# First attention on three F32R passes and row tiles, with x streamed through DRAM

## The diff under test

Every operand of the projections and outputs is split into a high and a low F32R part, and a product is the sum of three F32R matmuls (high by high, high by low, low by high). The scores do the same with each head's 32 rows as a row tile of TensorE, four heads into four banks, so the stacked copies go. Outputs of a batch, and the transposes and first projections of the next, are issued inside the 16 score steps, one or two a step; `num` and `den` have one bank each instead of two. x comes through a ring of three batches, the sums go to DRAM as `x1`, and the first FFN loads `X` from there ahead of its expert weights.

```diff
+        w_h = sb("a_w_h", [P, 4, CC, C], F32R)
+        w_l = sb("a_w_l", [P, 4, CC, C], F32R)
+        xt = sb("a_xt", [P, X_RING * ST, C])
+        yt = sb("a_yt", [P, ST, C])
...
-        q3 = ctx.enter_context(nc.sbuf_tensor("a_q3", [3 * HD, RING_HEADS, SEQ], F32R))
-        k3 = ctx.enter_context(nc.sbuf_tensor("a_k3", [3 * HD, RING_HEADS, SEQ], F32R))
+        xh = sb("a_xh", [P, CC, SEQ], F32R)
+        xl = sb("a_xl", [P, CC, SEQ], F32R)
+
+        q_h, q_l, k_h, k_l = (sb(f"a_{n}", [P, 2, SEQ], F32R) for n in ("q_h", "q_l", "k_h", "k_l"))
...
-        sc = ps("a_sc", [P, 2, SEQ])
-        num = ps("a_num", [P, 2, SEQ])
-        den = ps("a_den", [P, 2, SEQ])
+        sc = ps("a_sc", [P, 4, SEQ])
+        num = ps("a_num", [P, SEQ])
+        den = ps("a_den", [P, SEQ])
...
+        TURN = [("q", 1), ("k", 1), ("o", 0), ("o", 1), ("q", 2), ("k", 2), ("o", 2), ("o", 3), ("q", 3), ("k", 3),
+                ("x", 0), ("x", 1), ("x", 2), ("x", 3), ("q", 0), ("k", 0), ("v", 0), ("v", 1), ("v", 2), ("v", 3)]
+        OPENING = TURN[10:]
+        PER_TURN = len(TURN)
+
+        AT_STEP = [[n] for n in range(16)] + [[16, 17], [18, 19]]
...
+            load_x(0)
+            for k, (stage, src) in enumerate(((w[:, 0, :, :], wq), (w[:, 1, :, :], wk), (w[:, 2, :, :], wv), (v[:], wo))):
+                sp.dma_start(stage, src.rearrange("(c p) o -> p c o", p=P)).then_inc(w_loaded[k], 16)
+            for b in range(1, X_RING):
+                sp.wait_ge(x_loaded, 16 * b)
+                load_x(b)
             for b in range(BATCHES):
-                if b >= 1:
-                    sp.wait_ge(x_loaded, 16 * b)
-                sp.dma_start(X[:, ST * b:ST * (b + 1), :],
-                             x_dram.rearrange("(t p) c -> p t c", p=P)[:, ST * b:ST * (b + 1), :]).then_inc(x_loaded, 16)
-                if b == 0:
-                    for dst, src in ((w_q, wq), (w_k, wk), (w_v, wv), (w_o, wo)):
-                        sp.dma_start(dst[:], src.rearrange("(c p) o -> p c o", p=P)).then_inc(w_loaded, 16)
+
+                at = (b + 1, 6) if b + 1 < BATCHES else (b, 12)
+                for k in range(2):
+                    sp.wait_ge(pj_taken[k], earlier_on_bank(at[0], at[1] + k) + 1)
+                sp.dma_start(x1.rearrange("(t p) c -> p t c", p=P)[:, ST * b:ST * (b + 1), :], yt[:])\
+                    .then_inc(y_stored, 16)
+                if b + X_RING < BATCHES:
+
+                    sp.wait_ge(y_stored, 16 * (b + 1))
+                    sp.wait_ge(x_loaded, 16 * (b + X_RING))
+                    load_x(b + X_RING)
...
+            def thrice(out, lh, ll, rh, rl, start, stop):
+                pe.matmul(out, lh, rh, start=start, stop=False)
+                pe.matmul(out, lh, rl, start=False, stop=False)
+                return pe.matmul(out, ll, rh, start=False, stop=stop)
+
+            def weight(k, c, at=slice(None)):
+                return w_h[:, k, c, at], w_l[:, k, c, at]
+
+            def fill(what, bank, chunks=range(CC)):
+
+                kind, j = what
+                cols = slice(P * j, P * (j + 1))
                 for c in range(CC):
-                    if not first:
-                        bank_free(12 + c, b - 1)
-                    elif c >= 2:
-                        pe.wait_ge(pj_taken[c % 2], 1)
-                    for i in range(ST):
-                        ins = pe.transpose(pj[:, c % 2, P * i:P * (i + 1)], xn[:, i, P * c:P * (c + 1)], ident[:])
-                    ins.then_inc(pj_full, 1)
-
-            def project(n, b, chunks=range(CC)):
-
-                if 0 in chunks:
-                    bank_free(n, b)
-                kind, j = USES[n]
-                for c in chunks:
-                    if kind in "qk":
-                        ins = pe.matmul(pj[:, n % 2, :], (w_q if kind == "q" else w_k)[:, c, P * j:P * (j + 1)],
-                                        xnT[:, c, :], start=(c == 0), stop=(c == CC - 1))
+                    first, last = c == 0, c == CC - 1
+                    if kind == "x":
+                        ins = pe.transpose(pj[:, bank, P * c:P * (c + 1)], xn[:, c, cols], ident[:])
+                    elif kind in "qk":
+                        ins = thrice(pj[:, bank, :], *weight(Q if kind == "q" else K, c, cols),
+                                     xh[:, c, :], xl[:, c, :], first, last)
+                    elif kind == "v":
+                        ins = thrice(pj[:, bank, :], xh[:, c, cols], xl[:, c, cols], *weight(V, c), first, last)
                     else:
-                        ins = pe.matmul(pj[:, n % 2, :], xnT[:, c, P * j:P * (j + 1)], w_v[:, c, :],
-                                        start=(c == 0), stop=(c == CC - 1))
-                if CC - 1 in chunks:
-                    ins.then_inc(pj_full, 1)
-
-            def scores(s, b, heads):
-
+                        ins = thrice(pj[:, bank, :], at_h[:, c, cols], at_l[:, c, cols], *weight(O, c), first, last)
+                ins.then_inc(pj_full, 1)
...
+            def scores(s, b):
...
+                if not (isinstance(b, int) and b == 0 and s == 0):
+                    pe.wait_ge(sc_taken, b * (4 * N_STEP) + 4 * s)
+                for k_part, q_part, first, last in ((k_h, q_h, True, False), (k_h, q_l, False, False),
+                                                    (k_l, q_h, False, True)):
+                    for r in range(4):
+                        rows = slice(HD * r, HD * (r + 1))
+                        ins = pe.matmul(sc[:, r, P * kc:SEQ], k_part[rows, quad % 2, P * kc:P * (kc + 1)],
+                                        q_part[rows, quad % 2, P * kc:SEQ], start=first, stop=last)
+                ins.then_inc(sc_full, 1)
...
+                        scores(s, b)
+                    for n in AT_STEP[s]:
+                        if not skipped(b, n, last):
+                            operands_ready(TURN[n], b)
+                            pe.wait_ge(pj_taken[n % 2], earlier_on_bank(b, n))
+                            fill(TURN[n], n % 2)
                     if s >= 2:
-                        numerators(s - 2, b)
-                    if s < N_STEP:
-                        scores(s, b, (2, 3))
-                    if projecting:
-                        project(7 + s // 2, b, (s % 2 * 2 + 1,))
-                    if s >= 2:
-                        denominators(s - 2)
-                if not last:
-                    transposes(b + 1, False)
-                outputs(b, 12 if last else 16)
-
-            transposes(0, True)
-            pe.wait_ge(w_loaded, 64)
-            batch(0, False)
-            with pe.Fori(1, BATCHES - 1) as b:
-                batch(b, False)
-            batch(BATCHES - 1, True)
+                        if s == 2:
+
+                            n = len(OPENING) if isinstance(b, int) and b == 0 else None
+                            for k in range(2):
+                                pe.wait_ge(pj_taken[k], n // 2 if n else b * (PER_TURN // 2) + 3)
+                        values(s - 2, b)
...
+            def split_weight(k, stage):
+                act.wait_ge(w_loaded[k], 16)
+                nc.scalar.copy(w_h[:, k, :, :], stage).then_inc(w_high, 1)
...
+                out = xh[:, j, :] if kind == "x" else (q_h if kind == "q" else k_h)[:, j % 2, :]
+                nc.scalar.copy(out, pj[:, bank, :]).then_inc(high_ready, 1)
...
+            def take_numerator(quad, b):
+                act.wait_ge(pv_done, b * N_STEP + ST * (quad + 1))
+                if not (isinstance(b, int) and b == 0 and quad == 0):
+                    act.wait_ge(at_ready, b * QUADS + quad)
+                nc.scalar.copy(attn[:], num[:]).then_inc(num_taken, 1)
+
+            def attn_high(quad, b):
+                act.wait_ge(attn_ready, b * QUADS + quad + 1)
+                nc.scalar.copy(at_h[:, quad, :], attn[:]).then_inc(at_high, 1)
...
+                elif kind == "o":
+                    dve.wait_ge(pj_full, n + 1)
+                    if j == 0 and isinstance(b, int):
+                        dve.wait_ge(y_stored, b * 16)
+                    dve.tensor_tensor(yt[:, j, :], x_tile(b, j), pj[:, bank, :], ALU.add).then_inc(pj_taken[bank], 1)
+                else:
+                    high_part, low_part = {"x": (xh, xl), "q": (q_h, q_l), "k": (k_h, k_l)}[kind]
+                    at = j if kind == "x" else j % 2
+                    dve.wait_ge(high_ready, high + 1)
+                    dve.tensor_tensor(low_part[:, at, :], pj[:, bank, :], high_part[:, at, :].bitcast(F32),
+                                      ALU.subtract).then_inc(pj_taken[bank], 1)
+
...
-            def take_parts(n, b):
...
-                dve.tensor_scalar(high[:, m % 2, :].bitcast(U32), pj[:, n % 2, :].bitcast(U32), 0xFFFFF000, None,
-                                  ALU.bitwise_and).then_inc(high_ready, 1)
-                dve.wait_ge(high_ready, b * N_QK + m + 1)
```

(274 more changed lines are left out.)

116 lines of the change are left out of this document (26 added, 90 removed).

## The program it belongs to

```python
def _L0_attn_ref(x, Wq, Wk, Wv, Wo):     # x: (8, 512, 512), layernormed
    q, k, v = (proj(Wq), proj(Wk), proj(Wv))
    scores = jnp.einsum('bhqd,bhkd->bhqk', q, k) * scale
    w = jnp.where(causal, jax.nn.relu(scores - ATTN_THRESHOLD), 0.0)
    w = w / (jnp.sum(w, axis=-1, keepdims=True) + EPS)
    out = jnp.einsum('bhqk,bhkd->bhqd', w, v).swapaxes(1, 2).reshape(B, T, C)
    return jnp.einsum('btc,oc->bto', out, Wo)
...
x = x + _L0_attn_ref(_layernorm(x), Wq, Wk, Wv, Wo)
x = x + _L0_ffn_ref(_layernorm(x), ...)    # 8 experts, top 2, and a shared one
x = x + _L1_attn_ref(_layernorm(x), ...)
x = x + _L1_ffn_ref(_layernorm(x), ...)    # 64 experts, top 6, and a shared one
```

## Baseline

| | us |
|---|---|
| Median of 3 runs | 3099.75 (3091.93 to 3108.12) |
| Span of the profiled execution | 3110.6 |
| TensorE matmul busy | 2740.2 (88%) |
| VectorE busy | 1593.6 (51%) |
| ScalarE busy | 811.2 (26%) |
| GpSimd busy | 848.4 (27%) |

### Profiler output for the unedited kernel

One profiled execution on the slowest core, in us unless ns is written; L12 is line 12 of the kernel. 1 busy time (PEld: TensorE's weight loads), 2 busy tenths in 40 slices (PEclk: granted clock), 3 DMA queues, 4 the chain that ended last, 5 costly groups with the idle time before them and its releaser, 6 DMA issues. The chain is left out here.

```text
span 3110.6 us, 34808 instructions
## 1 busy us (share of the span) xinstructions
PE 2740.2 (88%) x10129; PEld 1352.0 (43%) x10130; DVE 1593.6 (51%) x3246; ACT 811.2 (26%) x1544; POOL 848.4 (27%) x1222
## 2 busy tenths in 40 slices
PE   7999999999889999599999798989958998388886
PEld 3433344334434554244444343434424444266664
DVE  6677666775422322122222399999886666022221
ACT  4456544664311111011111121121202221011110
POOL 1111111110012121123323332332002777444443
PEclk9999999999889999799999899989978888699998
DMA  4000000000411101042232311110004111299996
GB/s 162 1 1 0 0 0 0 0 0 0 138 57 14 27 14 14 27 156 91 88 94 88 105 41 34 34 34 20 1 20 122 56 59 44 73 259 254 260 260 165
DMA packets 108324, 218.76 MB, mean 70 GB/s; under 512 B 25696, under 2 KB 35040, under 8 KB 108256
## 3 DMA queue, kind: packets, MB, share of 16 engines
q10 hardware_dynamic: 34368, 89.67, 9.4%
q0 software_dynamic: 32640, 62.60, 8.5%
q1 hardware_dynamic: 41248, 65.67, 6.9%
HBM read 159.23 MB, written 58.64 MB: 70 GB/s over the span
## 5 line engine op out<-in xcount | busy, mean ns | idle before, releaser
L1228 PE MATMUL d_qkv_p<-w_p,d_xnT 128*128 128x512 f32 x768 | 346.8, 596 | 3.2 <-ACT d_xnT L1287 3.2
L341 ACT ACTIVATE a_w<-a_sc,a_shift 128x256 f32<-128x256 f32 (+3 forms) x512 | 242.2, 524 | 138.4 <-PE a_sc L226 133.3
L1000 PE MATMUL c_up<-w,c_xgT 128*128 x576 | 274.3, 599 | 1.6 <-ACT c_xgT L1026 1.6
L639 PE MATMUL b_up<-b_xnT,w_p 128*128 128x512 f32 x512 | 242.7, 637 | 14.0 <-DVE b_hT L846 14.0
L1624 POOL DMA_INDIRECT table<-e_token_now,e_slot_now x192 | 207.2, 1079 | 62.1 <-issue 62.1
L172 POOL TENSOR_TENSOR a_carrier<-a_eps 128x1 f32<-128x1 f32 x128 | 28.5, 222 | 699.1 <-ACT a_w L341 699.1
L1228 PEld LDWEIGHTS d_qkv_p<-w_p,d_xnT 128*128 128x128 f32 x768 | 142.1, 191 | 160.0 <-issue 156.3
L1245 PE MATMUL d_op<-d_wo,d_aoT 128*128 128x512 f32 x256 | 135.1, 677 | 66.7 <-ACT d_aoT L1305 66.7
L226 PE MATMUL a_sc<-a_q,a_k 96*128 96x256 f32 (+3 forms) x512 | 168.7, 394 | 9.5 <-ACT a_k L322 6.2
L639 PEld LDWEIGHTS b_up<-b_xnT,w_p 128*128 128x128 f32 x512 | 104.1, 206 | 146.4 <-issue 129.8
L226 PEld LDWEIGHTS a_sc<-a_q,a_k 96*128 96x128 f32 x512 | 84.2, 192 | 174.5 <-ACT a_w L341 123.6
(11 more groups left out here) (264 smaller groups left out, 4674.7 us busy)
## 6 DMA issues: line engine op xcount, KB each, us to landing
wg_ring<-in_w_gate_dram ACTq DMA_DIRECT2D x60, 384.0 KB, 4.9
wu_ring<-in_w_up_dram ACTq DMA_DIRECT2D x60, 384.0 KB, 6.2
wd_ring<-in_w_down_dram ACTq DMA_DIRECT2D x60, 384.0 KB, 7.2
expert_rows<-c_y ACTq DMA_DIRECT2D x72, 256.0 KB, 2.0
X<-in_x_dram SPq DMA_DIRECT2D x8, 1024.0 KB, 5.1
rows<-b_xn SPq DMA_DIRECT2D x8, 1024.0 KB, 6.5
rows<-e_xn SPq DMA_DIRECT2D x8, 1024.0 KB
out_dram<-X SPq DMA_DIRECT2D x8, 1024.0 KB, 4.3
```

Source lines behind the costliest of these rows:

```text
L341: nc.scalar.activation(w[:, s % 3, r, P * kc:SEQ], sc[:, r % 2, P * kc:SEQ], ACT.Relu, bias=shift[:], scale=ATTN_SCALE).then_inc(sc_taken, 1)
L639: ins = pe.matmul(up[:, 2 * (f % 2) + k, :], w[:, c, P * f:P * (f + 1)], xnT[:, c, :], start=(c == 0), stop=(c == CC - 1))
L1000: ins = pe.matmul(up[:, p, :], xgT[:, p, P * c:P * (c + 1)], w13[:, bass.ds(e * CC + c, 1), :].rearrange("p a f -> p (a f)"), start=(c == ...
L1228: ins = pe.matmul(qkv_p[:, j, :], xnT[:, l % 2, P * c:P * (c + 1)], w_p[:, c, C * j:C * (j + 1)], start=(c == 0), stop=(c == CC - 1))
```

## Measured

The kernel now needs 1.7% less time.

The kernel takes 3049.97 us (median of 4 runs, 3049.63 to 3050.45) against 3101.03 us before: a ratio of 0.9828, 95% interval 0.9805 to 0.9851. It is 51 us faster; 102 us were forecast, and the time lies inside the stated range (2935 to 3070 us). The profiled execution has a span of 3048.7 us (3110.6 before; that one lay 10 us above its median).

A forecast was written before the change was run, and what follows sets the result against it. TensorE was taken to bound the first attention. A net gain of 17 us a batch, 136 in all, less 34 us given back, made 3100 - 136 + 34 = 2998 us, range 2935 to 3070 us.

The forecast's parts named there:

- That TensorE bounds the stage: First attention: TensorE, over 90% busy, sets the time of about 98.3 us a batch, so work it drops is gained.
- The size of a pass: Projection and output fills: an F32R pass takes 0.22 us, a fill 2.6 instead of 3.47, saving 14 us a batch.
- Row tiles running together: Attention scores: twelve small matmuls take about as long as three; with fewer changes of work, 7 us a batch saved.
- The slower outcome that I named: Row tiles do not run together, passes take 0.28 us: scores lose 12 us a batch, fills save 2; about 3215 us.
- That ScalarE's relu fits behind the steps: Attention score steps: relu, copies, reciprocals and subtractions fit behind steps of about 4.5 us.
- The wait at a batch's end: First output waits for VectorE's last division, behind the next statistics: some 4 us a batch given back.
- What the first FFN gives back: Eight more megabytes ahead of the expert weights cost 24 us; the last store of x1 costs 5 us.

The follow-up runs named there:

- alternating series: The changed kernel with 72 more 512-column matmuls at the opening's end, alternating whole-array passes with row or column tiles, then waits and banks: 3091.23 us in one run.

## Afterwards

### Why the direction was right and the gain half as large

**The main cause of the 51 us is the three F32R passes in the place of one F32 product.** A fill is one projection or output of 128 by 512 values, summed over four chunks of 128 channels: four F32 products before, twelve F32R passes after. With the fills put back to F32 and all else of the change kept, the kernel took 3145.6 us: 96 us more than the changed kernel, and 42 us more than the old one (3103.4 us in the runs beside it). TensorE sets the time in this stage, so what a fill saves (3.63 us down to 2.96 in its place between the score steps) counts 128 times. The rest of the change together costs 42 us. The forecast had the fills at 112 us gained (14 a batch) and the rest at 10 us lost. The measured 3050 us lies inside its range (2935 to 3070 us), but by the range's width: what the sum counts did happen, but two of its terms were mis-sized.

The middle batches went from about 100 us (a batch's first projection at 118.81 and 720.71 us, six batches) to 88.9 us (a batch's first scores at 386.14 and 475.05 us). That is some 11 us a batch, and 17 were forecast (14 for the fills, 7 for the scores and fewer changes of work, less 4 for a wait). On TensorE the whole stage ended at 742 us in the place of 822. Two batch starts of the old kernel, then two of the changed one:

```profile
118.81 3.67 PE L206 MATMUL a_pj<-a_xnT,a_wq 128*128 128x512 f32 x8 [0.82 <-issue]
720.71 3.67 PE L206 MATMUL a_pj<-a_xnT,a_wq 128*128 128x512 f32 x8 [0.94 <-issue]
386.14 0.50 PE L280 MATMUL a_sc<-a_q_h,a_k_h 32*128 32x512 f32 x4
475.05 0.50 PE L280 MATMUL a_sc<-a_q_h,a_k_h 32*128 32x512 f32 x4
```

- **That TensorE bounds the stage** was right: busy tenths stayed at 9 in slices 2 to 9 while VectorE's and ScalarE's work fell, and dearer fills went straight into the total.
- **The size of a pass, the first step that failed.** I took half an F32 record (an F32 product of 512 columns is two records of 0.43 us), 0.22 us, as a pass's pace in a long series, so a fill would fall from 3.47 us to 2.6 and a batch gain 14 us. The 3.47 was read from lengths, which overlap; from start to start four old fills took 13.74 us (328.88 to 342.62), 3.43 each. Measured, a pass takes 0.231 us at the full granted clock, and the first pass of a fill 0.34 us: 2.87 us a fill, 9.0 us gained a batch, some 39 us less than forecast over eight batches. Of these, 21 are the 0.014 us by which each of 1,536 passes is dearer than 2.6 / 12, 14 the 0.11 us at the head of 128 fills, and the others the old length. The fill's 2.96 us inside a step has 0.1 us more at its last pass, before the work changes again; that is counted below, with the rest. The passes go by their moving columns: 16 in series took 0.23 us each with 128, 64 or 32 stationary columns and 0.118 us with 256 moving columns. The 0.11 us is put down to a change of tile shape: passes over the whole array that alternated with passes over a 32-row tile took 0.43 us each, 0.20 us more a change, while met semaphore waits and alternate banks between passes added at most 0.01 us. In the kernel the 0.20 us would be the 0.1 us before a change and the 0.1 us behind it.

  Beside this, the Trainium skill, page "TensorE: Matmul & The Clock Gate", section "Back-to-back issue gap", gives N / 2.4 + 2.5 ns at the full clock as the gap of an isolated matmul, about 216 ns for 512 columns, and about 131 ns for 512 columns in a sustained stream. The traces here have 231 ns for an F32R pass in a series, and the measurement decides. The Trainium skill, page "TensorEngine Tiling (Array Packing)", section "Key Properties", says that changing the tiling mode drains TensorE. The traces agree that such a change takes time, with the 0.43 us; that a drain is the reason no run here shows.
- **Row tiles running together** was right. Twelve score matmuls of 512 columns take 0.92 us, against 2.8 us one after another at 0.23. What is not fills and not the new wait went from about 45.4 us a batch (100.3 less 16 of 3.43) to about 37 us (88.9 less 16 of 2.87, the 4.4 us wait and the 1.5 us of slow clock): 8 us, where 7 were forecast. This is read from the two traces; the scores were not put back alone. The slower outcome that I named (3215 us) was 3100 + 8 x (12 - 2) + 34, and left out the 4 us a batch of the wait.
- **That ScalarE's relu fits behind the steps** held for most of them. TensorE waited for it 18 times, 18.1 us in all: in a middle batch twice, 0.9 us each, where the transposes of the next batch's x stand in the place of fills (0.95 and 0.93 us at 359.06 and 361.96 us), and in the last batch, which has none of the next one's work, 1.59 us twice.
- **The wait at a batch's end, the second step that failed.** I had put the price at 4 us. The wait was 4.36 us, but it also dropped the granted clock to 0.56 in the 3.7 us behind it, so the next fill took 4.53 us in the place of 3.00. The cause of most of it was an order on VectorE: 2.9 us of statistics for the next batch stood ahead of the 0.7 us that TensorE waited for. With the two swapped the wait was 1.53 us, the clock stayed at 1.00, and the kernel took 3028.0 us, 22 us less. The end of the last batch adds a 6.3 us wait, and behind it a half clock that the sum left out (a fill of 5.05 us).
- **What the first FFN gives back** was near. I had forecast 24 us for the reload of x ahead of the expert weights and 5 us for the last store. Between the last output fill and the second half of the first group's gate and up matmuls TensorE took 44 us before and 69 us after: 9 us more wait for the first rows (7.94 to 16.83 us) and 15 us more for the store behind the weights (9.91 to 25.07 us), 25 us in all in the place of 29. With that store moved ahead of the weights the second wait was 4.1 us, and the kernel took 3029.7 us. That takes away the old kernel's part of the wait too.

So of the 51 us that are missing from the forecast, the mis-sized fills hold some 39 and the wait with its clock some 13 (six of 5.9 us, 1.4 at the start of the last batch and 8.5 at its end, against eight of 4). Against them, the rest of a batch saved some 1 us more than forecast, 8 us in all, and the first FFN gave back 4 us less. Some 10 us are left over, in the opening, the first and last batch and behind the attention; they were not taken apart. All this is worked out from the traces; the wait's cause was also tried, and the passes' pace measured by itself.

### What to carry to other kernels

Price a pass by a series of its own type in the trace, not by half of another type's, and count the changes between whole-array, row-tiled and column-tiled work: 0.20 and 0.16 us each in the series here, at every step of the kernel. When fills are put between steps, look for the place where the new order makes TensorE wait for a chain through two engines, and put the operation that it waits for first on its engine; the idle of 4.4 us was paid twice, by the wait and by the clock behind it. Before data is moved through DRAM, look at what stands behind it in the same DMA queue.

### What the runs showed of the hardware that was not expected

- An F32R pass of 512 columns takes 0.231 us at full granted clock, whatever its stationary columns (32, 64 or 128), and about half that (0.118 us) with 256 moving columns. Half an F32 product's record of 0.43 us is 0.215 us.
- Alternating F32R with F32 matmuls cost nothing in a series, and neither did alternating 128 with 32 stationary columns that wrote output partitions 0 to 31. Alternating the whole array with a 32-row tile cost 0.20 us a change, and with 32 columns that wrote output partitions 32 to 63 some 0.16 us. Why the two 32-column cases differ (type or position) was not tried.
- After an idle of 4.36 us the granted clock was 0.56 over 3.7 us; after one of 1.53 us, in the run with the low part ahead of the statistics, it was 1.00. A short idle is not always free: in the last batch of the changed kernel two idles of 1.59 us with 1.4 us of work between them were followed by 0.50 from 714.1 to 719.4 us, with TensorE busy throughout. In the alternating series it was 0.50 from 48.5 to 66 us, though the records show TensorE busy throughout and without a wait.
